# Asking for more expert weights before the row list is built

### What is the reference?

```
x = x + tanh(g) * recurrent_attention(ctx, layernorm(x))      # 64 serial steps
x = x + tanh(g) * mixture_0(layernorm(x))                     # 16 experts, top 4, inner 256, 1 shared expert
x = x + tanh(g) * attention(layernorm(x), ctx)
x = x + tanh(g) * mixture_1(layernorm(x))                     # 16 experts, top 2, inner 128, shared inner 512

# mixture: the experts that each token chose, weighted
idx, w = top_k(scores(x @ gate_w.T)); w = w / sum(w)
out[t] = sum_k w[t,k] * (silu(x[t] @ Wg[idx].T) * (x[t] @ Wu[idx].T)) @ Wd[idx].T  + shared(x[t])
```

### What does the change do?

The one-hot tables move, for the first mixture to word 12288 of the region and for the second to word 15360. In the first mixture experts 0 and 1 are asked for once the expert list is known, and experts 2 to 4 when the second gather has landed; in the second mixture experts 0 to 4 are all asked for once the expert list is known.

```diff
-        lowhot = region[:, 3072:5120].bitcast(F16).rearrange("p (n x) -> p n x", n=NT * KM)
-        highhot = region[:, 5120:5120 + NT * KM * NBM // 2].bitcast(F16).rearrange("p (n x) -> p n x", n=NT * KM)
+        hots = [(region[:, at:at + 2048].bitcast(F16).rearrange("p (n x) -> p n x", n=NT * KM),
+                 region[:, at + 2048:at + 2048 + NT * KM * NBM // 2].bitcast(F16).rearrange("p (n x) -> p n x", n=NT * KM))
+                for at in (12288, 15360)]
...
-                weights(0)
-                landed(0)
-                sp.wait_ge(q("xg_in1"), 16)
-                for r in range(1, mo.R):
+                ahead = (2, mo.R)[m]
+                for r in range(ahead):
                     weights(r)
-                for r in range(1, mo.R - 1):
+                for r in range(ahead - 1):
                     landed(r)
+                if ahead < mo.R:
+                    landed(ahead - 1)
+                    sp.wait_ge(q("xg_in1"), 16)
+                    for r in range(ahead, mo.R):
+                        weights(r)
+                    for r in range(ahead, mo.R - 1):
+                        landed(r)
                 for r in range(mo.R, E):
                     weights(r)
                     landed(r - 1)
...
+                lowhot, highhot = hots[m]
```

### What did one profiled run look like?

One profiled execution on the slowest core, in us unless ns is written; L12 is line 12 of the kernel. 1 busy time (PEld: TensorE's weight loads), 2 busy tenths in 40 slices (PEclk: granted clock), 3 DMA queues, 4 the chain that ended last, 5 costly groups with the idle time before them and its releaser, 6 DMA issues.

```text
span 1306.5 us, 36488 instructions
## 1 busy us (share of the span) xinstructions
PE 1056.6 (81%) x14640; PEld 658.2 (50%) x14640; DVE 708.5 (54%) x2417; ACT 411.1 (31%) x1244; POOL 188.7 (14%) x361
## 2 busy tenths in 40 slices
PE   5777777777777777794199999999947767889998
PEld 3577777777777777752133333333423333335543
DVE  6655555555555555545544444443958885635535
ACT  2322222222222222211034444442147762115531
POOL 0000000000000000000011111112722310012222
PEclk8755555555555555557599999999979998889999
DMA  8000000000000000011464347353600004038744
GB/s 230 3 3 3 3 4 3 3 3 3 3 3 3 3 3 4 3 50 65 152 234 138 129 139 249 114 191 124 185 24 1 0 1 161 25 138 286 270 128 122
DMA packets 35700, 104.65 MB, mean 80 GB/s; under 512 B 6038, under 2 KB 6422, under 8 KB 32855
## 3 DMA queue, kind: packets, MB, share of 16 engines
q1 hardware_dynamic: 17366, 56.29, 12.9%
q0 software_dynamic: 8960, 29.37, 7.6%
q10 hardware_dynamic: 9216, 16.78, 3.4%
HBM read 79.32 MB, written 23.10 MB: 78 GB/s over the span
## 4 chain that ended last, share of the span: by engine, by line
PE 47%; DVE 22%; issue 16%; ACT 8%; DMA 4%; SPq 1%; POOL 1%; POOLq 0%; DVEq 0%; ACTq 0%
PE bank L1330 12%; PE bank L1194 10%; PE bank L1346 6%; PE bank L1215 4%; PE bank L1265 3%; ACT region L1079 2%; PE bank L1205 2%; PE bank L1318 2%; DMA work<-hid_d,tli 2%; DVE region L515 2%; PE bank L1171 2%; DVE xres L800 2%; ACT prob L992 2%; ACT tg L995 2%; DVE gsum L566 1%
## 5 line engine op out<-in xcount | busy, mean ns | idle before, releaser
L1330 PE MATMUL bank<-region,work 128*64 x512 | 197.2, 529 | 6.0 <-POOLq L905 6.0
L1333 PE MATMUL bank<-region,work 128*64 128x512 f32 (+1 forms) x512 | 197.0, 529 | 0.0
L771 DVE COPY region<-region 128x512 f32 (+1 forms) x256 | 94.9, 380 | 121.0 <-PE bank L1333 91.4
L1194 PE MATMUL bank<-va,region 128*16 128x2 f32 x4096 | 126.3, 167 | 20.8 <-ACT region L990 20.8
L1194 PEld LDWEIGHTS bank<-va,region 128*16 128x16 f32 x4096 | 119.3, 103 | 39.4 <-ACT region L990 37.9
L1171 PE MATMUL bank<-al,region 128*128 128x16 f16 x2080 | 115.9, 175 | 22.6 <-DVE al L562 18.9
L1171 PEld LDWEIGHTS bank<-al,region 128*128 128x128 f16 x2080 | 105.5, 104 | 31.8 <-DVE al L562 27.3
L909 POOL DMA_INDIRECT work<-hid_d,tli x64 | 60.9, 951 | 374.3 <-PE bank L1318 241.0
L1330 PEld LDWEIGHTS bank<-region,work 128*64 128x64 f32 x512 | 66.2, 139 | 95.8 <-issue 85.1
L1173 PE MATMUL bank<-al,region 128*128 128x16 f16 x2080 | 106.8, 174 | 0.0
L990 ACT ACTIVATE region<-region 128x112 f32<-128x112 f32 (+1 forms) x320 | 73.3, 282 | 96.4 <-DVE region L536 96.4
(11 more groups left out here) (240 smaller groups left out, 1697.4 us busy)
## 6 DMA issues: line engine op xcount, KB each, us to landing
region<-in_w SPq DMA_DIRECT2D x16, 1024.0 KB, 5.3
region<-in_w SPq DMA_DIRECT2D x32, 512.0 KB, 5.0
y_d<-work ACTq DMA_DIRECT2D x64, 256.0 KB, 2.5
hid_d<-hid SPq DMA_DIRECT2D x16, 256.0 KB, 3.8
region<-in_w SPq DMA_DIRECT2D x16, 256.0 KB, 5.7
region<-in_s SPq DMA_DIRECT2D x3, 1024.0 KB, 4.9
xres<-in_x SPq DMA_DIRECT2D x8, 256.0 KB, 4.0
region<-comb_d SPq DMA_DIRECT2D x2, 1024.0 KB, 10.0
```

Of the source, the lines that this page charges most:

```text
L771: v.tensor_copy(lane_up[m][:, c, :], wexp[m][0][:, bass.ds(at, 1), c, :].rearrange("p x n -> p (x n)")).then_inc(s["mx_up_rdy"], 1)
L1194: ins = t.matmul(EB[0:B, 2 * u:2 * u + 2], th[:, u * B:(u + 1) * B], va2[:, :], start=False, stop=(u == NU - 1))
L1330: t.matmul(bank[2 + b.par][0:mo.TG, 0:2 * I], xgT[b.par][:, c, 0:mo.TG], up[:, bass.ds(at, 1), c, :].rearrange("p x n -> p (x n)"), start= ...
L1333: t.matmul(bank[2 + b.par][mo.TG:P, 0:2 * I], xgT[b.par][:, c, mo.TG:P], lane_up[m][:, c, :], start=(c == 0), stop=(c == HC - 1)).then_inc ...
```

### What were the times without the change?

| | before |
|---|---|
| median of 3 runs | 1309.04 us (1308.19 to 1310.52) |
| profiled execution, its time | 1308.34 us |
| profiled execution, its span | 1306.5 us |
| PE busy | 1056.6 us (81%) |
| DVE busy | 708.5 us (54%) |
| ACT busy | 411.1 us (31%) |
| first mixture: first expert asked for, list of rows ready, first turn's matmuls begin | 627.96, 638.84, 651.32 us |
| second mixture: the same | 1125.60, 1156.14, 1162.38 us |

### What happened to the run time?

The changed kernel takes 1296.67 us (1295.77 to 1297.66, 4 runs) against 1309.78 us (1308.19 to 1311.08, 4 runs) for the kernel before in the same comparison: a ratio of 0.99, 95% interval 0.9888 to 0.9913, so between 11.4 and 14.7 us less. The span of the profiled execution fell from 1306.5 to 1294.0 us.

A forecast was written before the change was run, and what follows sets the result against it. The prediction took TensorE to bound both expert mixtures, one turn behind the other. It took 7.5 us for the first head and 3.3 us for the second, 10.8 us off 1309.04: 1298.2 us, range 1294.5 to 1302.5.

The forecast's parts named there:

- A lost gap at the head is carried whole to the end: Both mixtures: time TensorE loses in the first turns stays lost, since gathers, lane copies and slot reloads follow the turns.
- the 5.99 us wait for expert 1: First mixture, first turn: TensorE's 5.99 us wait for expert 1 goes; part of 7.5 us saved.
- the 1.81 us wait for the third gather: First mixture: TensorE's 1.81 us wait goes because the third gather is issued some 7.9 us earlier; part of 7.5 us.
- 7.9 forecast: First mixture: the third gather is issued some 7.9 us earlier than at 651.92 us.
- Both experts land by about 641 us: First mixture: two experts, 3 MB asked for near 628 us, land by about 641 us, before the transposed rows.
- the feared collision of loads and gathers: Early loads still moving slow three gathers to 7.1 us each: 15 us added, 10.8 saved, 1313 us; held unlikely.
- TensorE gets back 2.70 us: Second mixture: the second turn's copy no longer sits 8.53 us ahead of the first turn's gating; 2.70 us saved.
- 0.6 us back from the low clock in the second turn: Second mixture: second turn took 4.4 us against about 3.5 us of later turns, partly at low clock; 0.6 us saved.
- The sum, 10.8 us, to 1298.2 us: Whole kernel: 7.5 us from the first mixture and 3.3 us from the second, off 1309.04 us.

### Why was the prediction right, and which term was small?

The main cause of the measured outcome: at the head of each mixture TensorE stood still for a weight load that was asked for too late, and all later turns follow TensorE. Asking for the loads when the expert list is known, 11 us before the row list in the first mixture and 31 us in the second, takes the waits away. In the two traces the first mixture's head comes out 8.2 us sooner and the second's another 5.2 us sooner; the kernel went from 1309.78 to 1296.67 us. With the tables moved and the requests left as they were, it took 1309.74 us (at most 2.2 us less than before, by the interval), so the gain comes from the requests; with the first mixture's request alone 1302.19 us, with the second's alone 1307.16 us. Those two savings, 7.6 and 2.6 us, add up to 10.2 of the 13.1 us; their intervals (6.0 to 11.4 and 2.2 to 7.1 us) hold the 8.2 and 5.2 us of the traces.

- *A lost gap at the head is carried whole to the end.* It held inside the first mixture: the lead, by which the gathers start ahead of those of the kernel before, was 8.17 us at its sixth gather and 8.16 us at its fortieth and last, and with the first mixture's request alone 5.92 and 5.91 us. That 8.15 us were left at the first gather of the second mixture is in part luck: between these two places the executions of the other kernels lost 0.7 to 1.6 us against the kernel before, or won 0.1. Of the whole lead of 13.4 us after the second head, 12.5 reached the end.

- *First mixture: the 5.99 us wait for expert 1 goes, and the 1.81 us wait for the third gather; together 7.5 us.* It held, and 8.16 us were measured, though two terms that the sum didn't have happened to cancel. The first turn begins 6.28 us sooner, the gather is issued 7.91 us sooner (7.9 forecast) and its wait is gone. Against that, 1.06 us come back between the third turn's transposes and the second turn's matmuls: TensorE now meets VectorE's gating before it is done (0.84 us idle). And 1.13 us were won by luck: the first turn took 4.81 us, not 5.94, because the clock rose to full speed earlier in it. That part isn't the change's own: with the first mixture's request alone the same turn took 5.70 us, and that head won 7.1 us.

- *Both experts land by about 641 us.* It held, with room, although the two rows from which it took 6.3 us for one expert lie 6.41 us apart: the loads, asked for from 627.88 us, kept the DMA engines busy (share 1.00) until 637.00 us, and from 638.00 us to the first gather at 639.06 the share was 0.00. The copy that needs expert 1 started at 639.79 us. The first gather landed as before (first transposes at 642.62 us, 642.70 before), so the feared collision of loads and gathers, which was to end at 1313 us, didn't come. Its price was too high as well: it set 7.1 us against about 2 us for a gather, but the shortest of the 64 gathers before took 3.3 us to land, and the first one 3.56 us from its start to its transposes. Three slow gathers would have cost about 11 us, not 15 (an estimate from these rows).

- *Second mixture: VectorE's copy, ahead of the first turn's gating in its queue, waits no more for expert 1, and TensorE gets back 2.70 us.* It held: from the third turn's transposes to the second turn's matmuls it is 1.36 us, not 4.08, which is 2.72 us.

- *0.6 us back from the low clock in the second turn.* This is the term that was too small. The second turn shrank from 4.42 to 2.73 us, 1.69 us, its mean granted clock going from 0.61 to 1.00. The forecast had set the turn against a full later cycle of 3.5 us, which holds another transpose and another turning of the gated rows, and so compared two different stretches; the like stretch after is 2.73 us. Of the 0.9 us between even those two it counted only 0.6. That the gap was to blame was tested on the kernel before: with matmuls of no use in it the turn ran at full speed from its first row (granted clock 1.00), under denser DMA traffic (share 1.04 against 0.77). Another 0.82 us were won in the first turn of this mixture, where the mean clock was 0.50 before and 0.66 after; the waits ahead of that turn were the same (2.61 and 2.60 us in all), so this is a matter of when the clock rose in either execution. With the first mixture's request alone, whose second mixture asks as late as before, the same turn took 2.80 us too; there the wait for the gating grew to 3.71 us and took most of it back. So the quicker turn was luck, and it counts here because the wait is gone.

- *The sum, 10.8 us, to 1298.2 us.* Measured are 13.1 us by the medians and 12.5 us by the spans. The heads add up to 13.4 us; the forecast's terms were 7.5 and 3.3. Of the 2.6 us between, 1.1 us is the clock term of the second turn, 1.1 us and 0.8 us are the clock in the two first turns, 0.3 us is what the forecast took off the first mixture's two waits (7.5 of 7.8), 0.3 us that the first turn began 6.28 us sooner and not 5.99, and 1.06 us go off again for the gating. So about 2 of the 13.4 us are luck with the clock, and the term that the forecast mis-sized by its own working is the second turn, 1.69 us and not 0.6. About 0.9 us of the lead was lost late in the second mixture, where the lead of the kernel with the old requests moved by up to 1.1 us as well.

The Trainium skill, "TensorE: Matmul & The Clock Gate", section "Part 1: The HAM clock gate", says that the array is slowed by default and that activity releases it. The traces agree: in the kernel before, the granted clock was 0.50 from 642.70 to 645.40 us, in the first transposes after TensorE had stood 4.11 us, 1.00 from 659.07 to 665.17 us, in the first mixture's second turn, and 0.61 in the second mixture's turn behind the 2.70 us gap.

The Trainium skill, "DMA: Bandwidth & Descriptors", section "Issuing engines are not separate DMA queues", says that transfers of different engines run on the same 16 DMA engines and interleave. The traces agree: a gather of GpSimd that shared them with SyncE's weight loads took 7.15 us from its issue to the transposes that wait for it (651.92 to 659.07), and one issued at 640.54 in the changed kernel, ahead of the next loads, 3.45 us.

### What carries over to other kernels?

In a pipeline that runs at the pace of one engine, look at the first two turns apart from the rest: a transfer that they need should be asked for as soon as its address is known, and storage that only stands in its way is to be moved. Follow a late transfer through every queue that waits for it: here one expert held TensorE directly, VectorE's gating behind a copy, and GpSimd's next gathers, and filling one of these waits with work brought nothing while another stayed. When a gap in TensorE goes, count also the slow clock behind it, on the same stretch of work before and after.

### What was not expected of the hardware?

Ten matmuls in f32 over 512 columns show as twenty rows and took 9.53 us, 0.95 us for each matmul with a part of them at the low clock (mean granted clock 0.92); placed into the wait of 5.99 us, they lasted 3.5 us longer than it. The slow clock came late, too: before the change, the turn behind the 2.70 us gap began with rows 0.21 us apart, at 1170.08 us, and only from 1171.07 us on were they 0.43 us apart. And the slow rows at the start of the first mixture's first turn lasted 2.6 us in the changed kernel's execution and 4.3 us in that of the kernel with the first mixture's request alone, where this mixture's instructions are the same; that head won 1 us less.
